# Quarter pieces for the weight splits of a decoder kernel, with new instruction lists, a new input layout and a changed last step

### Which function is being tuned?

```python
x = x + memory_read(layernorm(x))                  # 256 -> 64 -> 256, gelu
x = x + cross_attention(layernorm(x), ctx_1024)    # one head of 256, 256 keys a core
x0 = x; x = layernorm(x)                           # x0 is added again at the end
for i in range(6):                                 # 6 layers, 16 heads of 64, window 64
    q, k, v = split(shift_tokens(x) @ Wqkv[i])
    q, k = rotary(l2norm(q) * q_scale[i]), rotary(l2norm(k) * k_scale[i])
    x = local_attention(q, k, v) @ Wo[i] + x
    s = shift_tokens(x)
    a, gate = split(layernorm(s) @ W1[i] + b1[i])
    x = (a * gelu(gate)) @ W2[i] + b2[i] + x
out = x0 + x
```

### What does the change do?

- Each chunk is split in four pieces of 256 columns (PIECES = 4); the first twelve are split in the front, six of them on ScalarE between the turns of the second norm and the exponentials, six behind the transposed probabilities. On GpSimd the last two of the front come after the third root.
- The lists of all engines are new; entries of the splits are doubled.
- Inputs of the front are laid out by partition in HBM (one run a partition), and the two broadcast inputs are stored already repeated.
- In the last step: the sum of `x2` and `mid` is made behind the norm, the last residual is one addition by column halves, each half is stored by itself, and TensorE runs 9 and 3 extra matmuls behind the shift and the turn of the norm.

```diff
-PIECES = 2
+PIECES = 4
-FRONT_PIECES = 6
+FRONT_PIECES = 12
 PE_START = [
...
-    ("unit", 0, 1, K), ("turn", 0, 0, K), ("unit", 0, 1, V), ("scores", 0, 0), ("turn", 0, 1, Q), ("unit", 1, 0, Q), ("turn", 0, 1, K),
+    ("unit", 0, 1, K), ("turn", 0, 0, K), ("scores", 0, 0), ("unit", 0, 1, V), ("turn", 0, 1, Q), ("unit", 1, 0, Q), ("turn", 0, 1, K),
...
 POOL_START = [
...
-    ("tables", -2), ("split", 0, 0), ("tables", -1), ("tables", 0), ("split", 0, 1), ("split", 0, 2), ("rotate", -1, 0, Q),
-    ("rotate", -1, 0, K), ("split", 0, 3), ("rotate", -1, 1, K), ("split", 0, 4), ("split", 0, 5), ("split", 0, 6), ("split", 0, 7),
-    ("rotate", -1, 1, Q), ("split", 0, 8), ("rotate", 0, 0, Q), ("split", 0, 9), ("rotate", 0, 0, K), ("split", 0, 10),
-    ("split", 0, 11), ("rotate", 0, 1, K), ("rotate", 0, 1, Q), ("tables", 1), ("rotate", 1, 0, Q), ("split", 2, 0), ("norm", -1),
+    ("rotate", -1, 0, Q), ("tables", -1), ("split", 0, 8), ("split", 0, 9), ("split", 0, 10), ("tables", 0), ("rotate", -1, 0, K),
+    ("rotate", -1, 1, K), ("split", 0, 11), ("rotate", -1, 1, Q), ("split", 0, 12), ("split", 0, 13), ("split", 0, 14),
+    ("split", 0, 15), ("split", 0, 16), ("split", 0, 17), ("rotate", 0, 0, Q), ("split", 0, 18), ("norm", -2), ("split", 0, 19),
+    ("rotate", 0, 0, K), ("split", 0, 20), ("norm", -1), ("split", 0, 21), ("split", 0, 22), ("split", 0, 23), ("rotate", 0, 1, K),
...
         def halves(name):
-            return D[name].rearrange("(k p) n -> p k n", p=P)
+            return D[name].rearrange("p (k n) -> p k n", k=HALVES)
...
-            sp.dma_start(x[:], D["x"].rearrange("(t p) d -> p t d", p=P)).then_inc(x_in, 16)
+            sp.dma_start(x[:], D["x"].rearrange("p (t d) -> p t d", t=TILES)).then_inc(x_in, 16)
...
-            sp.dma_start(bv[:], D["cross_bv"].broadcast_to([P, DIM])).then_inc(bv_in, 16)
+            sp.dma_start(bv[:], D["cross_bv"]).then_inc(bv_in, 16)
...
-            sp.dma_start(T["scales"][:, 0:1], scales_in[0:1].unsqueeze(0).broadcast_to([P, 1, 2, 2, HEAD_DIM // 2])).then_inc(T["scales_loaded"], 16)
+            sp.dma_start(T["scales"][:, 0:1], scales_in[:, 0:1]).then_inc(T["scales_loaded"], 16)
...
-            for piece in range(2):
-                W.split_high(act, piece)
             act.wait_ge(wqk_ready, 1)
             act.copy(wqk[:], fold_wqk[:]).then_inc(wqk_out, 1)
             for t in range(TILES):
                 turn(1, t)
-            for piece in range(2, 4):
+            for piece in range(6):
                 W.split_high(act, piece)
...
-            for piece in range(4, FRONT_PIECES):
+            for piece in range(6, FRONT_PIECES):
                 W.split_high(act, piece)
...
-            for piece in range(FRONT_PIECES):
+            for piece in range(FRONT_PIECES - 2):
                 W.split_low(pool, piece)
             root(2)
+            for piece in range(FRONT_PIECES - 2, FRONT_PIECES):
+                W.split_low(pool, piece)
...
-                sp.wait_ge(out_ready, t + 1)
-                sp.dma_start(D["out"][t * P:(t + 1) * P, :], res[t][:]).then_inc(out_stored, 16)
+                for h in range(HALVES):
+                    sp.wait_ge(out_ready, HALVES * t + h + 1)
+                    sp.dma_start(D["out"][t * P:(t + 1) * P, h * P:(h + 1) * P], res[t][:, h * P:(h + 1) * P]).then_inc(out_stored, 16)
...
+            def keep_busy(n):
+
+                pe.wait_ge(out_read, GROUPS * STEPS)
+                for _ in range(n):
+                    pe.matmul(mix[:, 0, :], ident, ident, start=True, stop=True)
             def shift_(m):
...
+                if m == STEPS - 1:
+                    keep_busy(9)
...
+                if m == STEPS - 1:
+                    keep_busy(3)
...
+                if layer_of(m) == DEPTH - 1:
+                    t = tile_of(m)
+                    dve.tensor_tensor(x2[:, t, :], x2[:, t, :], mid[t][:], ALU.add).then_inc(mid_summed, 1)
...
-                dve.tensor_tensor(res[t][:], acc[:], mid[t][:], ALU.add).then_inc(res_ready, 1)
-                if layer_of(m) == DEPTH - 1:
-                    dve.wait_ge(res_ready, m + 1)
-                    dve.tensor_tensor(res[t][:], res[t][:], x2[:, t, :], ALU.add).then_inc(out_ready, 1)
+                if layer_of(m) < DEPTH - 1:
+                    dve.tensor_tensor(res[t][:], acc[:], mid[t][:], ALU.add).then_inc(res_ready, 1)
+                else:
+                    dve.wait_ge(mid_summed, t + 1)
+                    for h in range(HALVES):
+                        cols = slice(h * P, (h + 1) * P)
+                        dve.tensor_tensor(res[t][:, cols], acc[:, cols], x2[:, t, cols], ALU.add).then_inc(out_ready, 1)
...
+    def per_partition(w):
+        return w.reshape(-1, P, w.shape[-1]).transpose(1, 0, 2).reshape(P, -1)
```

More of the change, by code:

```diff
@@ L84 @@
[L84 to L87, removed]
+    ("turn", 1, 0, K), ("shift", 0), ("unit", 1, 0, V), ("turn", 1, 1, Q), ("unit", 1, 1, K), ("norm_turn", 0), ("scores", 1, 0),
@@ new lines @@
+    ("up", 0, 0), ("up", 0, 1), ("up", 0, 2), ("unit", 1, 1, V), ("down", 0, 0), ("down", 0, 1), ("turn", 1, 1, K), ("turned", 1, 0),
+    ("input", 2), ("turned", 1, 1), ("scores", 1, 1), ("unit", 2, 0, Q), ("mix", 1, 0), ("mix", 1, 1), ("unit", 2, 0, K),
+    ("unit", 2, 1, Q), ("turned", 1, 2), ("turned", 1, 3), ("project", 1, 0), ("mix", 1, 2), ("mix", 1, 3), ("turn", 2, 0, Q),
+    ("project", 1, 1), ("turn", 2, 0, K), ("shift", 1), ("unit", 2, 0, V), ("unit", 2, 1, K), ("norm_turn", 1), ("scores", 2, 0),
@@ L88 @@
+    ("up", 1, 0), ("up", 1, 1), ("up", 1, 2), ("down", 1, 0), ("down", 1, 1), ("turn", 2, 1, K), ("turned", 2, 0), ("turn", 2, 1, Q),
+    ("unit", 2, 1, V), ("input", 3), ("turned", 2, 1), ("scores", 2, 1), ("unit", 3, 0, Q), ("mix", 2, 0), ("mix", 2, 1),
     ("unit", 3, 0, K), ("turned", 2, 2), ("unit", 3, 1, Q), ("turned", 2, 3), ("mix", 2, 2), ("mix", 2, 3), ("project", 2, 0),
     ("turn", 3, 0, Q), ("project", 2, 1), ("turn", 3, 0, K), ("shift", 2), ("unit", 3, 1, K), ("unit", 3, 0, V), ("norm_turn", 2),
-    ("turn", 3, 1, Q), ("scores", 3, 0), ("up", 2, 0), ("up", 2, 1), ("up", 2, 2), ("turn", 3, 1, K), ("down", 2, 0), ("down", 2, 1),
@@ L91 @@
[L91 to L94, removed]
@@ L95 @@
-    ("turn", 4, 1, Q), ("down", 3, 1), ("unit", 4, 1, V), ("input", 5), ("scores", 4, 1), ("turned", 4, 1), ("unit", 5, 0, Q),
-    ("mix", 4, 0), ("mix", 4, 1), ("unit", 5, 0, K),
+    ("scores", 3, 0), ("turn", 3, 1, Q), ("up", 2, 0), ("up", 2, 1), ("turn", 3, 1, K), ("up", 2, 2), ("down", 2, 0), ("down", 2, 1),
+    ("unit", 3, 1, V), ("turned", 3, 0), ("input", 4), ("scores", 3, 1), ("turned", 3, 1), ("unit", 4, 0, Q), ("unit", 4, 0, K),
+    ("mix", 3, 0), ("mix", 3, 1), ("turned", 3, 2), ("unit", 4, 1, Q), ("turned", 3, 3), ("mix", 3, 2), ("mix", 3, 3),
@@ L97 @@
+    ("project", 3, 0), ("turn", 4, 0, Q), ("project", 3, 1), ("turn", 4, 0, K), ("shift", 3), ("unit", 4, 0, V), ("unit", 4, 1, K),
+    ("norm_turn", 3), ("scores", 4, 0), ("up", 3, 0),
 ]
 ACT_START = [
-    ("split", 0, 6), ("input", 0), ("split", 0, 7), ("split", 0, 8), ("unit", 0, 0, Q), ("split", 0, 9), ("split", 0, 10),
-    ("unit", 0, 0, K), ("unit", 0, 1, Q), ("unit", 0, 0, V), ("turn", 0, 0, Q), ("split", 0, 11), ("unit", 0, 1, K), ("turn", 0, 0, K),
-    ("input", 1), ("exp", 0, 0, 0), ("exp", 0, 0, 1), ("unit", 1, 0, Q), ("unit", 0, 1, V), ("turn", 0, 1, Q), ("turn", 0, 1, K),
@@ L123 @@
+    ("exp", 4, 3, 0),
 ]
@@ L129 @@
[L129 to L133, removed]
@@ L146 @@
-    ("rotate", 4, 0, Q), ("squares", 4, 0, K), ("parts", 4, 0, K), ("rotate", 4, 0, K), ("squares", 4, 1, Q), ("scale_keys", 4, 0),
-    ("parts", 4, 1, Q), ("add_out", 3), ("norm_stats", 3), ("norm_apply", 3), ("squares", 4, 1, K), ("parts", 4, 1, K),
-    ("mask", 4, 0, 0), ("mask", 4, 0, 1), ("rotate", 4, 1, K), ("rotate", 4, 1, Q), ("mask", 4, 1, 0), ("mask", 4, 1, 1),
-    ("value", 3, 0), ("softmax", 4, 0), ("value", 3, 1), ("scale_keys", 4, 1), ("value", 3, 2), ("residual", 3), ("softmax", 4, 1),
@@ new lines @@
+    ("mask", 0, 2, 0), ("mask", 0, 2, 1), ("mask", 0, 3, 0), ("parts", 1, 0, K), ("mask", 0, 3, 1), ("softmax", 0, 2),
+    ("softmax", 0, 3), ("rotate", 1, 0, Q), ("rotate", 1, 0, K), ("scale_keys", 1, 0), ("squares", 1, 1, Q), ("parts", 1, 1, Q),
+    ("add_out", 0), ("rotate", 1, 1, Q), ("norm_stats", 0), ("norm_apply", 0), ("mask", 1, 0, 0), ("mask", 1, 0, 1),
+    ("squares", 1, 1, K), ("parts", 1, 1, K), ("softmax", 1, 0), ("rotate", 1, 1, K), ("mask", 1, 1, 0), ("value", 0, 0),
+    ("value", 0, 1), ("mask", 1, 1, 1), ("value", 0, 2), ("scale_keys", 1, 1), ("softmax", 1, 1), ("residual", 0), ("input", 2),
@@ new lines @@
+    ("value", 1, 0), ("value", 1, 1), ("scale_keys", 2, 1), ("mask", 2, 1, 0), ("value", 1, 2), ("softmax", 2, 0), ("mask", 2, 1, 1),
+    ("residual", 1), ("softmax", 2, 1), ("input", 3), ("mask", 2, 2, 0), ("mask", 2, 2, 1), ("mask", 2, 3, 0), ("mask", 2, 3, 1),
```

(94 more changed lines are left out.)

174 lines of the change are left out of this document (81 added, 93 removed).

### What does the profiler show before the change?

The page is one execution under the profiler, slowest core; times in us unless marked ns, Lnnn a source line. Parts: engine busy times, 40 slices in busy tenths (PEclk is TensorE's granted clock), DMA queues, the critical chain, the costliest instruction groups (busy, mean ns, idle before and its releaser), DMA issues.

```text
span 412.4 us, 9306 instructions; the slowest of 8 cores (405.8 to 412.4 us)
## 1 busy us (share of the span) xinstructions
PE 388.7 (94%) x3102; PEld 325.6 (79%) x3102; DVE 300.5 (73%) x895; ACT 287.6 (70%) x798; POOL 225.0 (55%) x254
## 2 busy tenths in 40 slices
PE   7797799999999999999999999999999999999867
PEld 6486567877977878988988878888888889889656
DVE  1225998787778787787887697897697888787512
ACT  4253396984886984977976878976778957847702
POOL 1058955875623956535967436978257788034000
PEclk9599999999999999999999999999999999999989
DMA  7895230322295002395003691004790003701000
GB/s 172 263 281 200 65 117 12 104 67 103 58 315 190 15 13 103 110 283 184 14 2 103 176 352 49 15 2 133 224 308 20 10 20 124 217 0 28 15 0 13
DMA packets 17342, 46.19 MB, mean 112 GB/s; under 512 B 2512, under 2 KB 4752, under 8 KB 17296
## 3 DMA queue, kind: packets, MB, share of 16 engines
q1 hardware_dynamic: 16208, 44.75, 34.8%
q10 hardware_dynamic: 1088, 0.85, 0.8%
HBM read 42.19 MB, written 0.26 MB: 103 GB/s over the span
## 4 chain that ended last, share of the span: by engine, by line
PE 77%; DVE 5%; POOL 3%; ACT 3%; issue 2%; POOLq 0%; DVEq 0%; ACTq 0%
PE ring L849 21%; PE ring L957 16%; PE acc L922 10%; PE acc L971 6%; PE ring L891 5%; PE ring L862 4%; PE score L876 3%; PE mix L907 3%; PE score L880 2%; PE mix L909 2%; POOL weights_low L356 2%; ACT probs L1018 2%; PE mix L910 1%; DVE probs L1185 1%; PE ring L933 1%
## 5 line engine op out<-in xcount | busy, mean ns | idle before, releaser
L356 POOL TENSOR_TENSOR weights_low<-raw_weights,weights_high 128x512 fp32r<-128x512 f32 x72 | 99.4, 1401 | 34.7 <-ACT weights_high L351 33.8
L1018 ACT ACTIVATE probs<-probs,shift 128x128 f32<-128x128 f32 x192 | 74.9, 394 | 9.8 <-DVE shift L1176 9.6
L957 PE MATMUL ring<-xnT,weights_whole 128*128 128x128 f32 x576 | 69.7, 280 | 0.9 <-ACT xnT L1042 0.9
L957 PEld LDWEIGHTS ring<-xnT,weights_whole 128*128 128x128 f32 x576 | 67.6, 196 | 2.5 <-ACT xnT L1042 1.3
L849 PE MATMUL ring<-weights_high,xs_high 128*128 128x512 f32 x144 | 62.8, 436 | 2.2 <-DVE xs_low L1123 1.0
L1176 DVE CUSTOM_DVE_ANT_0 probs<-score,const,query_scale 128x128 f32<-128x128 f32 x192 | 56.3, 346 | 5.2 <-PE score L881 2.7
L849 PE MATMUL ring<-weights_low,xs_high 128*128 128x512 f32 x144 | 56.9, 395 | 0.0
L849 PE MATMUL ring<-weights_high,xs_low 128*128 128x512 f32 x144 | 56.7, 394 | 0.0
L1077 POOL TENSOR_SCALAR sums_sq<-sums_sq 128x8 f32<-128x8 f32 x48 | 12.8, 267 | 75.3 <-DVE sums_sq L1139 73.9
L1000 ACT ACTIVATE with_sin<-ring 128x512 f32<-128x512 f32 x48 | 28.6, 595 | 30.8 <-PE ring L849 19.4
L922 PE MATMUL acc<-weights_whole,oT 128*128 128x256 f32 x192 | 45.6, 385 | 0.3 <-ACT oT L1034 0.3
(11 more groups left out here) (133 smaller groups left out, 750.8 us busy)
## 6 DMA issues: line engine op xcount, KB each, us to landing
raw_weights<-in_weights SPq DMA_DIRECT2D x36, 512.0 KB, 10.6
weights_whole<-in_weights SPq DMA_DIRECT2D x18, 512.0 KB, 4.5
weights_whole<-in_weights SPq DMA_DIRECT2D x24, 384.0 KB, 5.5
v_mid<-v SPq DMA_DIRECT2D x24, 128.0 KB, 2.3
weights_whole<-in_weights SPq DMA_DIRECT2D x6, 256.0 KB, 7.3
const<-in_const SPq DMA_DIRECT2D x1, 512.0 KB, 11.5
scales<-in_qk_scales SPq DMA_DIRECT2D x1, 320.0 KB, 16.2
wk_mem<-in_mem_wk ACTq DMA_DIRECT2D x1, 256.0 KB, 3.8
```

The costliest lines, as they stand in the source:

```text
L356: eng.tensor_tensor(low, raw, high.bitcast(FP32), ALU.subtract).then_inc(self.low_made, 1)
L957: last = pe.matmul(up_block(m, kind, j)[1], w[:, h, at:at + P], xnT[:, h, :], start=(h == 0), stop=(h == HALVES - 1))
L1018: last = act.activation(probs[:, G % 2, h, :], probs[:, G % 2, h, :], ACT.Exp, bias=shift[:, G % 2, h:h + 1], scale=-1.0, accum_out=sums[: ...
```

### How long did it take before?

| | |
|---|---|
| three runs, us | 426.75, 412.54, 427.31 |
| profiled execution, its own time | 414.22 us |
| span of that profile (slowest core, 4) | 412.4 us |
| cores of that profile | 405.8 to 412.4 us |
| TensorE busy | 388.7 us (94%), 3102 matmuls |
| VectorE busy | 300.5 us (73%) |
| ScalarE busy | 287.6 us (70%) |
| GpSimd busy | 225.0 us (55%) |
| split low, GpSimd, 128 x 512 | 72 pieces, 99.4 us, mean 1401 ns |
| split high, ScalarE, 128 x 512 | 72 pieces, 42.0 us, mean 620 ns |
| exp, ScalarE, 128 x 128 | 192, 74.9 us, mean 394 ns |

### Faster or slower?

Change in run time: -1.4%.

| | before | changed kernel |
|---|---|---|
| times of the comparison, us | 412.44 to 427.31 | 407.00, 407.03, 407.34, 426.46 |
| median of each, us | 419.64 | 407.18 |
| profiled execution, its own time / span | 414.22 / 412.4 | 407.00 / 405.1 |
| ratio, 95% interval | | 0.9864 (0.9841 to 0.9886) |

In some executions of most kernels here the cores of one die or of both have a lower granted clock, and the slowest takes 424 us or more; such executions, and such cores where a profile has them, are left out of every comparison. What remains is about 412.5 us against 407.1 us, or 5.4 us less. So the kernel is 1.4% faster: inside the 2% band, and clear of noise.

A forecast was written before the change was run, and what follows sets the result against it. The prediction took TensorE to bound the kernel's middle and sought gains at both ends: 2.5 + 1.0 + 1.7 + 0.6 = 5.8 us off 412.5 us, hence 406.7 us, 8 in 10 between 400 and 413 us.

The forecast's parts named there:

- The middle gets nothing: Between 210 and 270 us TensorE is busy 59.84 of 60 us; new lists remove no work there, so no gain.
- 2.5 us of the 4.0 us wait for the key weights: At the front, the per-partition layout saves 2.5 us of TensorE's 4.0 us wait for the cross-attention key weights.
- The order of the splits stays; 0.9 us more on GpSimd's chain, as much back by finer hand-over, and 1 us from the scores put ahead: Front, layer 0 splits: six more pieces add 0.9 us; hand-over and earlier scores return that and 1 us more.
- The fills save 1.7 us: At the end, filling matmuls save 1.7 us of the 1.9 us that 48 matmuls lose to the lower clock.
- Residual and stores by halves: 0.6 us: At the end, one of two residual additions (0.43 us) leaves the path and half stores hide more: 0.6 us.
- The way to the other side: Quarter pieces cost more on GpSimd and ScalarE, 2 us each over five layers: 417 us; slower by over 2% 0.06.

The follow-up runs named there:

- the next kernel's: The kernel before with the changed last step alone (fills, one residual addition, stores by halves): 424.6 to 426.1 us, not compared; six cores have spans of 403.9 to 410.4 us.

### Why the prediction came near in its sum and was wrong in its parts

The forecast was 406.7 us, from a base of 412.5 us, the lowest time of before and not its median (426.75 us then). The kernels took 407.1 us against 412.5 us, a ratio of 0.9864 (0.9841 to 0.9886). The main cause of the measured gain is not one thing. With the input layout alone the kernel took 410.1 us, 2.5 us less on the slowest core (ratio 0.9939, 0.9896 to 0.9983) and 1.1 us less to the first q/k/v unit on the median core. The last step is worth 2.0 us on the median core (1.8 to 2.8 us by core). The new lists together with quarter pieces are worth 2.0 us: with the lists of before and two pieces a chunk the changed kernel took 409.2 us. The changed order of the front takes back about 0.8 us, by the rows and not by a run of its own. That the 5.8 us of the forecast came within 0.4 us of the measured 5.4 us is luck: its terms were off in both directions.

- **"The middle gets nothing."** Between 210 and 270 us TensorE was busy for 59.84 of 60 us before, and 59.66 us after. The direction held, but the size was not zero: from the shift of step 0 to that of the last step the changed kernel takes 0.37 us more on the median core. Quarter pieces in the lists of before cost 0.4 us there too.
- **"2.5 us of the 4.0 us wait for the key weights."** This step failed, though the layout alone did bring 2.5 us: the size came out by luck. It took the wait of one core for that of the kernel. In the kernel before only the slowest core waited 4.0 us for them (one other for 0.4 us), and on that core the wait cost more than itself: the matmuls behind it ran at a granted clock of 0.54 between 10 and 20 us, and the first q/k/v unit came 5.7 us behind the median core's. The changed kernel's slowest core reached that unit 5.2 us earlier, its median core 0.5 us. The metric gains less than 5.2 us because the next slowest core then sets it.
- **The clock behind that wait was not in the sum.** TensorE idled for 4.0 us for the transfer, from 9.4 to 13.4 us; its clock fell from 2.4 to 1.2 GHz during the wait (granted 0.50 from 11 us) and stayed there until 21 us. The Trainium skill ("TensorE: Matmul & The Clock Gate", section "HAM oscillation — how this bites in real kernels") says the same of waits for a DMA between bursts of matmuls: the next burst starts at the lower clock. By that, the trace agrees: on this core the wait and the clock are one cost. The clock can fall there without the wait, however: in two of the six profiles with the new layout one core had no wait for the key weights and yet a granted clock of 0.50 from about 11 to 13 us, and reached its first unit at 32.1 and 32.7 us.
- **"The order of the splits stays; 0.9 us more on GpSimd's chain, as much back by finer hand-over, and 1 us from the scores put ahead."** This step failed too, in size and in mechanism. The piece itself was sized well: two quarters took 1.45 us in the front (0.7 us forecast for one), and GpSimd's busy time rose from 225 to 235 us (11 forecast). The gain was 2.0 us rather than 1.0: step 0 takes 1.8 us less than with the lists of before, where its scores begin 13.5 to 15.4 us after the first unit and not 12.3 to 12.8. The finer hand-over gave nothing: quarters in the lists of before took 409.0 us, halves 409.2 us. What the quarters do is something the forecast did not have: they keep the new lists of GpSimd and VectorE in time with each other. With two pieces of 512 columns in the new lists the kernel lost 4.9 us between the first and last shift. There VectorE waited 3.3 us for key scales of GpSimd that came late behind a split, and a scaling of 0.69 us took 1.75 us beside a split, against 1.08 us with pieces of 256 columns. The Trainium skill ("SBUF — State Buffer", section "SBUF: two separate sides") describes a port pair that VectorE and GpSimd take in turn, each for a whole instruction. By that, the trace agrees: each of 15 scalings that met a split with 0.34 us or more still to run ended 0.55 us after it.
- **"The fills save 1.7 us."** Right: the 48 matmuls of the last up-projection went from 7.1 us on the median core to 5.46 us on all. Without the fills the changed kernel has them at 6.9 to 8.2 us, and takes 409.9 to 411.0 us.
- **"Residual and stores by halves: 0.6 us."** Over-sized: behind the start of the last down-projection the chain is 0.3 us shorter (5.8 us to 5.5 us). The first half of the last addition takes 0.29 us where two whole ones took 0.43 us each, but the two half stores take 0.81 us to issue where one took 0.35 us, and the last still has to land.
- **Nothing in the forecast for the front's order.** The last two quarter pieces of the front now run beside the last norm of the front on VectorE, whose two instructions went from 0.73 to 1.54 us. The first unit comes 0.6 us later than with the layout alone on the median core.
- **The way to the other side**, splits that arrive late for TensorE in every layer, did not come about; in the middle TensorE has no wait for them. It is not far off, however: in the same lists with two pieces a chunk a late split delays GpSimd's key scales, these delay VectorE, and the kernel loses about 1 us in each layer.

Left open: why the granted clock falls near 31 us on some cores (five of eight in the changed kernel) and not on others, though all idle for about 1.6 us and then 0.9 us just before it.

### What carries over to other kernels?

When the time is that of the slowest core, read a wait on all cores before pricing it. An input wait that one core shows is worth that core's lateness, clock included, but only down to the next slowest core: here 5.2 us on the core and 2.5 us in the metric. Order and piece size of work on two engines that hold each other up are one choice: the lists made for quarter pieces lost 4.9 us with halves, and quarters in the lists made for halves gained nothing. Filling matmuls in a tail of short dependent steps were cheap and sure here: with 12 small ones the 48 matmuls behind them took 1.5 us less or better on every core.

### What did the runs show of the hardware?

- With the old layout, the wait for one 256 KB load was 4.0 us on one core of eight in one profile and 3.5 us on another core in the next kernel's; in none of the six profiles with the new layout was the wait longer than 0.8 us, or a core's first unit later than 32.7 us, against 36.3 us. From 8 to 21 us the old layout moved 212 to 269 GB/s by core, the new one 306 to 332 GB/s.
- A fall of TensorE's clock is not always paid for. A core with a fall near 31 us took 1.6 us longer for step 0 than one without with the lists of before, and 0.4 to 0.6 us longer with the new ones.
- An instruction of VectorE that meets a GpSimd split of 512 columns near its start took 1.75 us for 0.69 us; with 256 columns 1.08 us. It ended 0.55 us after the split did, in 15 of 15 cases. A pair of instructions in the front took 1.54 us for 0.73 us.
